# Two layers of a graph network on one core: late copies spread out, statistics moved ahead of the bias, and three VectorE steps cut into quarters

**Profiler page.** How to read it: one execution, slowest core, us unless ns; L and a number is a source line. 1 busy time by engine, 2 the same in 40 slices (tenths; PEclk the granted TensorE clock), 3 DMA queues, 4 the chain that set the end, 5 groups by cost and what they waited for, 6 DMA issues and landing times.

```text
span 1263.6 us, 26407 instructions
## 1 busy us (share of the span) xinstructions
PE 1190.6 (94%) x8396; PEld 1063.7 (84%) x8396; DVE 1047.1 (83%) x3248; ACT 730.3 (58%) x1917; POOL 854.6 (68%) x799
## 2 busy tenths in 40 slices
PE   5889999999999999999999899999999999999982
PEld 2689999999999998999998788888888888888761
DVE  5898888888888888889856688898888988889773
ACT  2757777777777777777773344444444444444540
POOL 4766676767776677667317477777777777777544
PEclk9999999999999999999989999999999999999996
DMA  6789999999999999989667855555555566665431
GB/s 186 224 285 299 318 305 313 303 324 303 322 320 328 310 336 309 316 298 326 222 215 236 238 158 175 156 178 180 167 179 176 189 195 199 198 199 185 154 131 55
DMA packets 122094, 300.36 MB, mean 238 GB/s; under 512 B 20795, under 2 KB 73674, under 8 KB 120228
## 3 DMA queue, kind: packets, MB, share of 16 engines
q1 hardware_dynamic: 83090, 200.57, 48.1%
q0 software_dynamic: 37680, 95.10, 23.6%
q10 hardware_dynamic: 1186, 3.00, 0.7%
HBM read 190.35 MB, written 167.21 MB: 283 GB/s over the span
## 4 chain that ended last, share of the span: by engine, by line
PE 68%; DVE 17%; DMA 4%; issue 4%; ACT 3%; POOL 1%; SPq 1%; DVEq 0%; ACTq 0%
PE psum L1219 13%; PE psum L1075 8%; PE psum L1273 7%; PE psum L1256 7%; PE psum L1129 6%; PE psum L1091 6%; PE psum L1099 4%; PE psum L1211 4%; PE psum L1115 2%; DVE normz_parts L383 2%; DMA h_rows<-zh 2%; DVE keep L855 2%; DVE norm_parts L383 2%; DVE prod L846 2%; PE psum L1244 2%
## 5 line engine op out<-in xcount | busy, mean ns | idle before, releaser
L690 POOL DMA_INDIRECT keep<-x,own_rows x196 | 216.1, 1102 | 136.4 <-ACT zh L1361 88.6
L690 POOL DMA_INDIRECT rows<-h_rows,from_rows x196 | 222.2, 1134 | 96.4 <-issue 58.8
L695 POOL DMA_INDIRECT nodes<-keep,end_rows x196 | 206.7, 1054 | 92.4 <-issue 57.3
L690 POOL DMA_INDIRECT rows<-x,src_cols_sb x196 | 206.6, 1054 | 75.0 <-issue 74.7
L1075 PE MATMUL psum<-keep,prod 128*128 128x128 f32 x1568 | 225.9, 288 | 19.2 <-DVE prod L849 18.5
L1075 PEld LDWEIGHTS psum<-keep,prod 128*128 128x128 f32 x1568 | 194.3, 194 | 24.8 <-DVE prod L849 21.5
L1219 PE MATMUL psum<-w_c_sb,turned 128*128 128x264 f32 x784 | 199.9, 388 | 0.3 <-ACT turned L1444 0.3
L1091 PE MATMUL psum<-w_b_sb,summed 128*128 128x64 f32 x1176 | 164.2, 276 | 0.0
L1459 ACT ACTIVATE total<-psum 128x264 f32<-128x264 f32 x196 | 76.1, 388 | 132.1 <-PE psum L1273 132.1
L1219 PEld LDWEIGHTS psum<-w_c_sb,turned 128*128 128x128 f32 x784 | 137.6, 191 | 17.2 <-ACT turned L1444 1.0
L1452 ACT ACTIVATE wh<-psum,scale 128x264 f32<-128x264 f32 x196 | 94.2, 481 | 97.4 <-PE psum L1219 97.4
(11 more groups left out here) (164 smaller groups left out, 2376.5 us busy)
## 6 DMA issues: line engine op xcount, KB each, us to landing
nodes<-x SPq DMA_DIRECT2D x100, 500.0 KB
kept_rows<-keep SPq DMA_DIRECT2D x49, 768.0 KB
keep<-kept_rows SPq DMA_DIRECT2D x49, 768.0 KB, 6.9
h_rows<-rows SPq DMA_DIRECT2D x49, 512.0 KB, 3.7
h_rows<-zh SPq DMA_DIRECT2D x47, 512.0 KB
lens_sb<-src_rows SPq DMA_DIRECT2D x49, 224.0 KB, 8.0
scan_mask<-mask_rows SPq DMA_DIRECT2D x49, 160.0 KB
rows<-x,src_cols_sb POOLq DMA_INDIRECT x196
```

Of the source, the lines that this page charges most:

```text
L690: pool.indirect_dma_start(into[g % D][:, u], None, table, bass.IndirectOffsetOnAxis(ap=index[:, t:t + 1], axis=0)).then_inc(landed[g % D], 16)
L695: pool.indirect_dma_start(io.nodes, bass.IndirectOffsetOnAxis(ap=sh.end_rows[:, t:t + 1], axis=0), target[g % D][:, u], None, bounds_check ...
```

**Old kernel.**

| quantity | value |
| --- | --- |
| median of 3 runs | 1273.04 us (1271.22 to 1281.17) |
| time of the profiled execution | 1265.35 us |
| its span in the profile | 1263.6 us |
| TensorE busy (matmul) | 1190.6 us, 94% |
| VectorE busy | 1047.1 us, 83% |
| GpSimd busy | 854.6 us, 68% |
| ScalarE busy | 730.3 us, 58% |
| TensorE idle before the sums of the second stage (L1256), released by the load of kept rows | 3.4 us |
| granted TensorE clock, mean | 0.985 of full speed |

**Reference program.**

```python
h = jnp.maximum(_layernorm(x), 0.0)
x = x + _L0_gnn_ref(h, edge_attr_4, edge_attr_10, ..., src, dst)   # first stage
h = jnp.maximum(_layernorm(x), 0.0)
x = x + _L1_gnn_ref(h, W, a, src, dst)                             # second stage

def _L0_gnn_ref(...):          # 25000 edges, 50000 nodes, 256 features
    src = node_in[edge_src]
    ...                        # products with edge attributes, times 64x64 weights
    messages = msg_ang * msg_rad
    return segment_sum(messages, edge_dst) / sqrt(16.0)

def _L1_gnn_ref(h, W, a, src, dst):
    Wh = einsum('nf,hfd->hnd', h, W)                     # 8 heads of 32
    e = leaky_relu(s1[:, src] + s2[:, dst], 0.2)
    ex = exp(e - seg_max[:, dst])
    attn = ex / segment_sum(ex, dst)[:, dst]
    return segment_sum(attn[:, :, None] * Wh[:, src], dst)
```

**Patch.** The last eight copies are no longer issued in one row before the loads of the second stage, but two after each of the first four groups' loads. In the first stage `source_stats(g + 2)` goes ahead of `target_bias(g - 3)`. In the second stage `weigh`, the quotient and the addition are done in four instructions of one tile each in place of two of two tiles, and what waits for them (the sums on TensorE, the scatter on GpSimd) waits for single tiles.

```diff
+PARTS = 4
+PART = G // PARTS
...
             for b in range(2):
                 load_carried(b)
-            for k in range(COPIES - LATE_COPIES, COPIES):
-                copy(k)
             for j in range(NG):
                 load_kept(j)
...
                 if j >= 1 and there(j + 2):
                     load_masks(j + 2)
+                if 2 * j < LATE_COPIES:
+                    copy(COPIES - LATE_COPIES + 2 * j)
+                    copy(COPIES - LATE_COPIES + 2 * j + 1)
...
                     for u in range(G):
-                        if u % 2 == 0:
-                            pool.wait_ge(result_ready, 2 * (j - 4) + u // 2 + 1)
+                        if u % PART == 0:
+                            pool.wait_ge(result_ready, PARTS * (j - 4) + u // PART + 1)
                         scatter(j - 4, u)
...
-                for h in range(2):
-                    two = slice(2 * h, 2 * h + 2)
-                    dve.tensor_tensor(out[:, two, :, 0:HID], wh[:, j % R3, two, :, 0:HID],
-                                      out[:, two, :, HID:HW].broadcast_to([P, 2, HEADS, HID]), ALU.mult).then_inc(weighted_ready, 1)
+                for h in range(PARTS):
+                    some = slice(h * PART, (h + 1) * PART)
+                    dve.tensor_tensor(out[:, some, :, 0:HID], wh[:, j % R3, some, :, 0:HID],
+                                      out[:, some, :, HID:HW].broadcast_to([P, PART, HEADS, HID]), ALU.mult).then_inc(weighted_ready, 1)
...
-                dve.wait_ge(result_step, j * 3 + 1)
-                for h in range(2):
+                dve.wait_ge(result_step, j * (PARTS + 1) + 1)
+                for h in range(PARTS):
...
-                for h in range(2):
-                    two = slice(2 * h, 2 * h + 2)
-                    dve.wait_ge(result_step, j * 3 + 2 + h)
-                    dve.tensor_tensor(target[slot][:, two], target[slot][:, two], shared_out[:, two], ALU.add).then_inc(result_ready, 1)
+                for h in range(PARTS):
+                    some = slice(h * PART, (h + 1) * PART)
+                    dve.wait_ge(result_step, j * (PARTS + 1) + 2 + h)
+                    dve.tensor_tensor(target[slot][:, some], target[slot][:, some], shared_out[:, some], ALU.add).then_inc(result_ready, 1)
...
                 if there(g - 6):
                     scores_out(g - 6)
+                if there(g + 2):
+                    source_stats(g + 2)
                 if there(g - 3):
                     target_bias(g - 3)
-                if there(g + 2):
-                    source_stats(g + 2)
                 if there(g - 2):
                     targets(g - 2)
...
-                if u % 2 == 0:
-                    pe.wait_ge(weighted_ready, 2 * j + u // 2 + 1)
+                if u % PART == 0:
+                    pe.wait_ge(weighted_ready, PARTS * j + u // PART + 1)
```

More of the change, by code:

```diff
@@ L960, in quotients @@
                 dve.wait_ge(total_out, (j + 1) * G)
-                wait_past(dve, result_ready, 2 * j)
+                wait_past(dve, result_ready, PARTS * j)
                 dve.reciprocal(inv[:], total[:, j % R3, :, :, HID]).then_inc(result_step, 1)
-                dve.wait_ge(result_step, j * 3 + 1)
-                for h in range(2):
-                    two = slice(2 * h, 2 * h + 2)
-                    dve.tensor_tensor(shared_out[:, two].rearrange("p g (h d) -> p g h d", h=HEADS), total[:, j % R3, two, :, 0:HID],
-                                      inv[:, two].unsqueeze(3).broadcast_to([P, 2, HEADS, HID]), ALU.mult).then_inc(result_step, 1)
+                dve.wait_ge(result_step, j * (PARTS + 1) + 1)
+                for h in range(PARTS):
+                    some = slice(h * PART, (h + 1) * PART)
+                    dve.tensor_tensor(shared_out[:, some].rearrange("p g (h d) -> p g h d", h=HEADS), total[:, j % R3, some, :, 0:HID],
+                                      inv[:, some].unsqueeze(3).broadcast_to([P, PART, HEADS, HID]), ALU.mult).then_inc(result_step, 1)
                 dve.wait_ge(kept_in[slot], 16 * (j // D + 1))
-                for h in range(2):
-                    two = slice(2 * h, 2 * h + 2)
-                    dve.wait_ge(result_step, j * 3 + 2 + h)
-                    dve.tensor_tensor(target[slot][:, two], target[slot][:, two], shared_out[:, two], ALU.add).then_inc(result_ready, 1)
+                for h in range(PARTS):
+                    some = slice(h * PART, (h + 1) * PART)
+                    dve.wait_ge(result_step, j * (PARTS + 1) + 2 + h)
+                    dve.tensor_tensor(target[slot][:, some], target[slot][:, some], shared_out[:, some], ALU.add).then_inc(result_ready, 1)
             columns()
@@ L1448, in projected @@
                     act.wait_ge(scale_ready, j + 1)
-                    wait_past(act, weighted_ready, 2 * (j - R3 + 1))
+                    wait_past(act, weighted_ready, PARTS * (j - R3 + 1))
                     wait_past(act, scores_in, j - R3 + 1)
@@ L1456, in totals_out @@
                 if u == 0:
-                    wait_past(act, result_ready, 2 * (j - R3 + 1))
+                    wait_past(act, result_ready, PARTS * (j - R3 + 1))
                 act.wait_ge(total_done, j * G + u + 1)
```

**After the run.**

| | median | range | runs |
| --- | --- | --- | --- |
| before | 1275.03 us | 1263.85 to 1281.17 | 20 |
| after | 1291.49 us | 1276.07 to 1303.82 | 20 |

What follows compares the result with a forecast made beforehand. The prediction took TensorE to bound both stages; 1273 us less 13 (statistics), 3 (copies) and 0.5 (earlier first quarters) made about 1256.5 us, predicted as 1257 us, range 1250 to 1270.

Steps and rivals of the forecast that it cites:

- so this fits, and nothing steady is gained: Second stage: three steps in quarters add at most 0.93 us a group, within VectorE's 1.19 us idle; no steady gain.
- strongest way to the other side: Second stage: quarters cost VectorE 1.9 us a group, pace 0.7 slower, near 1290 us; slower by over 1% given 0.06.
- The statistics ahead of the bias: First stage: VectorE does bn_stats while awaiting ScalarE's guess; some 13 of TensorE's 16.0 us wait come back.
- The copies: Between the stages: copies moved behind the reloads of kept rows return about 3 of TensorE's 3.4 us idle.
- Earlier first quarters: Second stage: first quarters being ready earlier may save 0.5 us at the end.

**Why the prediction was wrong.**

The forecast was 1257 us (1250 to 1270), faster. Measured were 1291.49 us against 1275.03, ratio 1.0102.

**The main cause: the weighting in four quarters holds GpSimd.** With only the weighting put back into halves, and all the rest of the change kept, the kernel took 1255.67 us against 1270.62 of the kernel before (ratio 0.9873). With only the weighting in quarters, beside the moved statistics, it took 1294.85 against 1276.25 (1.0159). One gather or scatter of each group meets the weighting. With halves it ends 0.24 us after the last half and takes about 1.44 us in place of 0.95; with quarters it ends 0.85 us after the last quarter and takes 2.64. GpSimd's eight transfers then take 12.1 us a group where TensorE needs 11.31, and the scatters hold back the reloads that TensorE's sums and lookups wait for: the queue waited 447.0 us for scatters in the second stage, in place of 117.6, and TensorE, busy without a pause before, was busy 95 us of 100. From the first sums to the end the profiled execution took 593.9 us in place of 557.5.

The Trainium skill, page "SBUF — State Buffer", section "SBUF: two separate sides", says that VectorE and GpSimd share a pair of memory ports as an exclusive lock, and that VectorE takes it for an instruction with two inputs in SBUF too, but then only against GpSimd instructions that read SBUF. That GpSimd can't write the descriptors of its DMAs meanwhile, it says of VectorE's two-port modes, which by the same section a tensor_tensor does not have. The trace agrees in so far as a transfer is held beside the weighting, whose two inputs lie in SBUF. It differs in that the weighting is such a tensor_tensor and holds a DMA all the same, and in the release: for a copy instruction the section has about 0.115 us after VectorE's end, here it was 0.85 us after the piece that counts. The addition, whose inputs lie in SBUF too, showed no hold: in the kernel before, the transfer at 907.10 us lay beside it and took 0.95 us. So no run here shows that the ports are the reason.

**The step that failed** is the one on the second stage: "so this fits, and nothing steady is gained". It priced the twelve quarters on VectorE alone, at most 0.93 us a group against 1.19 us of idle time, and put the effect on every other engine at nothing. As a bound on VectorE the price held: a quarter took 406 ns, the three steps together about 0.4 us a group more, and with quotient and addition in quarters VectorE kept 49.2 us of idle time before the logits and the kernel gained. In place of nothing, the second stage lost 36.4 us from its first sums to the end, through GpSimd: at 0.8 us a group more, 49 groups make about 39, an estimate. The trace of before already had GpSimd without a pause from 730 to 1180 us, at 11.3 us a group, in step with TensorE. Its 78 us busy of 100, with 0.30 us of issue after each of some 71 transfers, fill the time, and the prediction did not reckon with it. The prediction's strongest way to the other side had VectorE run out of idle time and came to 1290 us. That this nearly meets the 1291.49 measured is chance: VectorE did not become the pace.

**The statistics ahead of the bias** were forecast to give back some 13 us, and did. TensorE's wait for the last product fell from 16.0 to 2.1 us. Alone, this move gave a ratio of 0.9900 (0.9857 to 0.9942), 12.7 us of 1270.62. In the profiled execution, 15.0 us were gained at the last message, but TensorE did the lookups between the stages (matmuls that find which rows to gather) at a granted clock of 0.50, and 5.6 us were left at the first sums; the profiled executions are single ones, and the timed ratio counts.

**The copies** were forecast to return 3 us. With halves, spread copies gave a ratio of 0.9907, copies in one row 0.9900: nothing that can be measured. The wait for the kept rows was gone with the copies in one row too, once the statistics were moved. What was not seen is the order of the queue. The last two copies stand behind a load (L640) that waits for the third group's sums:

```profile
727.18 0.22 SPq L640 DMA_DIRECT2D from_prev<-carried_rows  x1
727.45 0.29 SPq L597 DMA_DIRECT2D scan_mask<-mask_rows  x1
727.78 1.15 SPq L591 DMA_DIRECT2D nodes<-x  x2
...
735.57 1.03 POOL L698 DMA_INDIRECT nodes<-keep,end_rows  x1 [24.52 <-DMA nodes<-x]
```

The copies were issued at 727.78 us and GpSimd's first scatter waited until 735.57. With halves the same wait (23.8 us) cost nothing, and with the copies back in one row and all three steps in quarters the kernel was as slow as the changed one (1.0095). So the late start is not the cause.

**Earlier first quarters** were forecast to save 0.5 us at the end; no run could show so little.

**What to carry to other kernels.**

Look for every engine that never pauses, not only for the one that the chain names: count its instructions in a window of steady work and set the time of its group, issue included, against the slowest engine's. Count by starts, not by what overlaps a window. Where GpSimd issues gathers and scatters near that limit, the way VectorE cuts an instruction can be part of GpSimd's price; read the duration of the transfers beside it before and after. Test the parts of a change one by one: here one part gave 1%, one nothing, and one cost more than the whole gain.

**What the runs showed of the hardware.**

- A GpSimd transfer that meets the weighting ended 0.82 to 0.91 us after the weighting's first piece, for first pieces of 256 to 1024 elements and cuts into one, two or three; it could end while a later piece ran (tiles cut 1+1+2). A single instruction over all four tiles held it as long after its end as the quarters did (2.05 and 2.25 us after the weighting's start). Four quarters are an exception that is not explained: there it ended 0.82 to 0.89 us after the fourth.
- The hold also reaches a transfer that had started 1.0 us before the weighting, when by itself, at 0.95 to 1.0 us, it would have been about through: with tiles cut 1+1+2 one such took 2.22 us.
- Which operands matter is open: one that started beside the quotient in halves took 1.26 us, beside the addition 0.95.
- A stage that ends earlier can meet a lower clock: the same 16 matmuls of a lookup took 3.73 us at a granted clock of 0.50 and 2.02 us at full clock, and in that execution, whose chain of work ran through these lookups, 5.6 of 15.0 us gained were left behind them. TensorE had been busy 8.79 of 10 us in the stretch (630 to 640 us) before the clock fell. What made it fall was not tried.
